# Context pieces written as one run a partition, and the rank table moved to the router's weights

**Profiler page.** The page is one execution under the profiler, slowest core; times in us unless marked ns, Lnnn a source line. Parts: engine busy times, 40 slices in busy tenths (PEclk is TensorE's granted clock), DMA queues, the critical chain, the costliest instruction groups (busy, mean ns, idle before and its releaser), DMA issues.

```text
span 126.8 us, 3234 instructions; the slowest of 8 cores (125.5 to 126.8 us)
## 1 busy us (share of the span) xinstructions
PE 111.7 (88%) x1303; PEld 71.0 (56%) x1303; DVE 71.5 (56%) x249; ACT 55.8 (44%) x177; POOL 22.3 (18%) x34
## 2 busy tenths in 40 slices
PE   5939998998988779797998999949889999999992
PEld 2327675667948656496763593417374324555571
DVE  0114799799557952659646229999724583322310
ACT  3001897999325991359950225260530124222220
POOL 7002756300003049120480100000001000000000
PEclk9995999999999999999999999999999999999999
DMA  2798999998799999930002999999100000000000
GB/s 31 153 216 216 241 282 324 295 318 298 232 355 333 310 327 330 349 133 0 5 0 101 274 287 317 310 289 349 71 0 0 5 0 0 0 0 0 8 0 21
DMA packets 7757, 21.49 MB, mean 169 GB/s; under 512 B 957, under 2 KB 4799, under 8 KB 6335
## 3 DMA queue, kind: packets, MB, share of 16 engines
q1 hardware_dynamic: 7311, 20.63, 52.6%
q10 hardware_dynamic: 432, 0.66, 2.5%
HBM read 21.22 MB, written 0.07 MB: 168 GB/s over the span
## 4 chain that ended last, share of the span: by engine, by line
PE 39%; issue 25%; DVE 21%; DMA 10%; ACT 1%; SPq 1%; POOLq 0%; POOL 0%; DVEq 0%
PE bank L947 11%; DMA arena<-in_ctx_main 10%; PE bank L964 6%; PE bank L621 5%; PE bank L769 4%; PE bank L628 3%; DVE e L1109 3%; PE bank L955 2%; PE bank L661 2%; DVE e L1062 2%; DVE mx L1068 2%; DVE arena L1194 1%; PE bank L737 1%; DVE arena L1238 1%; DVE rw L1104 1%
## 5 line engine op out<-in xcount | busy, mean ns | idle before, releaser
L628 PE MATMUL bank<-idle 128*128 128x512 f16 x110 | 29.5, 405 | 3.4 <-DVE arena L1349 1.7
L628 PEld LDWEIGHTS bank<-idle 128*128 128x128 f16 x110 | 10.8, 106 | 16.1 <-issue 4.6
L469 ACT ACTIVATE e<-e,shift,rinv 128x64 f32<-128x64 f32 x31 | 13.2, 428 | 1.6 <-DVE shift L1075 1.6
L769 PE MATMUL bank<-arena,e 128*64 128x129 f32 x156 | 10.2, 277 | 2.9 <-DVE e L1109 2.1
L769 PEld LDWEIGHTS bank<-arena,e 128*64 128x64 f32 x156 | 8.5, 136 | 4.4 <-DVE e L1109 3.1
L355 POOL TENSOR_TENSOR aqk<-aqk 128x1024 f16<-128x1024 f32 x4 | 8.4, 2130 | 12.4 <-ACT aqk L461 6.3
L605 ACT ACTIVATE arena<-bank 128x256 f32<-128x256 f32 x8 | 3.1, 384 | 15.4 <-PE bank L947 15.4
L1423 DVE SCALAR_TENSOR_TENSOR arena<-arena,bank 128x256 f32<-128x256 f32 x8 | 3.4, 419 | 10.7 <-ACT arena L605 10.7
L621 PE MATMUL bank<-q,arena 128*128 128x64 f16 x234 | 8.0, 193 | 0.7 <-ACT q L445 0.7
L348 POOL TENSOR_TENSOR ln_r<-ln_var,minus_half 128x1 f32<-128x1 f32 x3 | 1.7, 558 | 37.3 <-DVE ln_var L1006 37.3
L621 PEld LDWEIGHTS bank<-q,arena 128*128 128x128 f16 x234 | 7.4, 98 | 1.4 <-ACT q L445 1.0
(11 more groups left out here) (195 smaller groups left out, 221.1 us busy)
## 6 DMA issues: line engine op xcount, KB each, us to landing
gu_early<-in_gu SPq DMA_DIRECT2D x4, 1024.0 KB, 23.0
aqk<-in_aqk SPq DMA_DIRECT2D x1, 2048.0 KB, 16.2
dn_early<-in_dn SPq DMA_DIRECT2D x4, 512.0 KB, 24.2
aqk<-in_gu SPq DMA_DIRECT2D x2, 1024.0 KB, 10.9
arena<-in_gu SPq DMA_DIRECT2D x2, 1024.0 KB, 13.7
arena<-in_ctx_main SPq DMA_DIRECT2D x3, 512.0 KB, 12.5
av<-in_av SPq DMA_DIRECT2D x1, 1024.0 KB, 19.2
wo<-in_wo SPq DMA_DIRECT2D x1, 1024.0 KB, 21.3
```

The costliest lines, as they stand in the source:

```text
L469: ins = act.activation(e32[:, t], e32[:, t], ACT.Exp, scale=rinv[:, t:t + 1], bias=shift[:, t:t + 1], accum_out=sm[:, t:t + 1])
L628: pe.matmul(bank[:, b, :], idle16[:, 0:P], idle16[:], start=True, stop=True)
L769: last = pe.matmul(U[c * N:(c + 1) * N], e32[:, t], X[:, t, c], start=(t == 0), stop=(t == MT - 1))
```

**Starting point.**

| what | before |
|---|---|
| median of three runs | 129.54 us (128.95 to 137.34) |
| profiled execution, its own time | 128.89 us |
| its span, slowest core / all cores | 126.8 us / 125.5 to 126.8 us |
| TensorE busy | 111.7 us, 88% of the span |
| VectorE, ScalarE, GpSimd busy | 71.5, 55.8, 22.3 us |
| the chain that ended last: PE, issue, DVE, DMA | 39%, 25%, 21%, 10% of the span |
| of it, the context loads | 10% of the span |
| loads of 4 context tiles each, issue to landing | 10.4, 12.5, 14.5 us |
| packets of all DMA queues | 7757, 21.49 MB; 4799 under 2 KB |

**Task.**

```python
# x: (8, 64, 256); ctx: (8, 1601, 256); one batch row per core
def reference(x, ctx, ...):
    x = x + slot_attention(layernorm(x), ctx)   # rmsnorm(ctx) -> keys, values; then 3 times:
                                                #   q, softmax over the 64 slots, update, GRU cell
    x = x + cope_attention(layernorm(x))        # 16 heads of 64, contextual positions
    x = x + moe(layernorm(x))                   # 8 experts of 512, the best two of each token
    return x
# the router takes softmax(x @ gate_w) and its two largest; among equal logits the first expert wins
```

**Patch.** The host now lays the twelve whole tiles out with the free columns in place (zeros), so that a piece of four tiles is one run of 4 x 258 floats a partition on both sides, and the load writes the free columns too. The rank table leaves `const`, which is now 256 columns wide, and becomes a third row group of the router's weights `gw`. The order of the loads, the tail's load and all arithmetic on the chip stay.

```diff
-        const = sb("const", [P, 2 * P + E])
+        const = sb("const", [P, 2 * P])
         ident, avg = (const[:, i * P:(i + 1) * P] for i in range(2))
-        rank = const[:, 2 * P:]
...
-        X = arena1[:, 0:MT * C * (P + 1)].rearrange("p (t c n) -> p t c n", t=MT, c=C)
+        ROW = C * (P + 1)
+        X = arena1[:, 0:MT * ROW].rearrange("p (t c n) -> p t c n", t=MT, c=C)
...
-        gw = sb("gw", [P, C, E])
+        gw = sb("gw", [P, C + 1, E])
+        rank = gw[:, C]
...
             for k, (t0, t1) in enumerate(loads):
-                sp.dma_start(X[:, t0:t1, :, 0:P], d["ctx_main"][:, t0:t1]).then_inc(in_X[k], 16)
+                sp.dma_start(arena1[:, t0 * ROW:t1 * ROW], d["ctx_main"][:, t0 * ROW:t1 * ROW]).then_inc(in_X[k], 16)
...
-        "gw": rows(L0_ffn_gate_w),
+        "gw": lay(np.concatenate([rows(L0_ffn_gate_w), rank], axis=1)),
...
-            ctx_main=lay(main.reshape(P, MR, C, P)),
+            ctx_main=lay(np.pad(main.reshape(P, MR, C, P), ((0, 0), (0, 0), (0, 0), (0, 1))).reshape(P, -1)),
```

More of the change, by code:

```diff
@@ L1473 @@
     eye = np.eye(P, dtype=np.float32)
-    const = np.concatenate([
-        eye, same / 2,
-        np.broadcast_to(np.float32(E) - np.arange(E, dtype=np.float32), (P, E))], axis=1).astype(np.float32)
+    const = np.concatenate([eye, same / 2], axis=1).astype(np.float32)
+    rank = np.broadcast_to(np.float32(E) - np.arange(E, dtype=np.float32), (P, 1, E)).astype(np.float32)
     wkv = np.asarray(L0_attn_Wkv)
```

**Forecast.** The prediction took the DMA engines to bound the first 17 us, with the last-ending chain starting at the second context piece. Gains of 0.6 and 0.9 us made 1.5 us off 129.5: 128.0 us expected, range 126.0 to 129.6.

**Effect.** Run time went up by 1.1%.

| what | before | after |
|---|---|---|
| median, four runs each | 129.25 us | 130.25 us |
| ratio, 95% interval | | 1.0108 [1.0061, 1.0155] |
| profiled execution: its own time / span of its slowest core | 128.89 / 126.8 us | 131.41 / 129.4 us |
| packets of all DMA queues | 7757 | 5069 |
| TensorE's first read of `const`, slowest core | 8.72 us | 8.09 us |

The kernel became slower by 1.1%. The last five lines come from the traces of all eight cores; that of the changed kernel is of the slowest of its four executions.

The account below looks back on a forecast made before the run.

Parts of the forecast that it names:

- the context pieces land 1 to 2 us earlier: First 17 us: 1.5 MB of context take some 4.8 instead of 6.5 us, so its pieces land 1 to 2 us earlier.
- the engines were slow there because of the 512-byte runs: First 17 us: busy DMA engines move 237 to 268 GB/s during the context's 512-byte runs, against 328 later with longer ones.
- `const` and `wqk` land earlier and the clock's first fall shrinks: Ahead of the second context piece: both loads land a microsecond sooner; a shorter clock fall may give back another.
- this reaches the end: Later stages, chained through the engines, take the start's shift over whole: 1.5 us off 129.5.
- The 0.6 us of the second piece: First transposes: an earlier second context piece alone gives about 0.6 us, before TensorE's own order binds.
- the 0.9 us of `const` and `wqk`: Start of TensorE: half of two microseconds, one from earlier loads and one from a shorter clock fall, counted as 0.9 us.
- the two forecast terms: Gains at the kernel's start: 0.6 us from the second context piece and 0.9 us from `const`, `wqk` and the clock.
- the clock would only give something back: Query matrix, 3.49 us at a clock fallen to 0.50 after idling: a shorter fall may give back a microsecond.
- longer context runs could take the engines from other loads: Strongest way to no gain: `wqk` and `const` land about a microsecond later, TensorE idles longer, ending at 130.0 us.

**Why the prediction was wrong.**

The prediction gave 128.0 us, 1.5 us off; measured were 130.25 us and a ratio of 1.0108 [1.0061, 1.0155].

The main cause: with the context in long runs, `iw_row` (the input norm's weights, a load of 128 KB that reads one row 128 times, last on ScalarE's queue) reaches VectorE later (median of the cores 12.0 us, before 11.1; slowest core 13.04 us). It scales the query matrix, so on all eight cores the query now waits for it. TensorE, which the earlier `const` and `wqk` had let run ahead, stands idle meanwhile (on the slowest core in three waits of 0.64, 1.28 and 0.99 us), and its granted clock falls to 0.50 for 3 us and more on five of the eight cores. With `iw_row` replicated over the partitions by the host and nothing else altered, the changed kernel took 0.9938 [0.9875, 1.0001] of the time before: the lateness shrinks (median of the cores 10.25 us), and the late fall of the clock is gone from its trace.

**That the context pieces land 1 to 2 us earlier: right, at the low end.** The second piece came 1.0 us sooner by the median of the cores, the third 1.1 us.

**That the engines were slow there because of the 512-byte runs: in the main wrong.** The prediction read this from 237 to 268 GB/s between 7 and 11 us, against 328 later. Over 7 to 10 us the eight cores moved 198 GB/s in the mean with the short runs and 198 with the long ones. With `iw_row` replicated they moved 284 with the short runs and 288 with the long ones. So in this stretch it was the one-row load, which the prediction put at nothing, that kept the engines slow. Only earlier, at 5 to 7 us, did the long runs show: 284 GB/s against 260.

**That `const` and `wqk` land earlier and the clock's first fall shrinks: right.** On the slowest core of each trace `const` was read at 8.09 us instead of 8.72, the product of the query matrix took 1.99 us instead of 3.49, and it was done 2.1 us sooner. By the median of the cores `const` came 0.8 us and the end of the product 0.7 us sooner. 0.9 us had been counted, as the half of two microseconds, which would be 1.0. The remnant of 32 bytes a partition that `const` lost had cost no packet of its own.

**That this reaches the end: the step that failed.** The prediction took `const`, `wqk` and the second context piece for all that the query waits on. The query matrix needs `iw_row` too, which had landed in time before on seven of the eight cores, where the transposes of the second piece ended last. The 0.6 us of the second piece and the 0.9 us of `const` and `wqk` both ran into it: by the median of the cores the query began at 14.9 us, before at 14.8. With `iw_row` replicated and six more fillers on TensorE the ratio was 0.9917 [0.9857, 0.9977], about 1.1 us of 129, but that these are the two forecast terms is not shown. Replicating `iw_row` in the kernel before gave 0.9987 [0.9932, 1.0042], and yet took the average core from 125.1 to 124.3 us, below the 124.6 us of the changed kernel with replicated rows.

**That the clock would only give something back: wrong.** It was taken for a loss that shrinks. A new fall came, from about 16 us on. With ten more fillers around the first transposes the clock stayed at 1.000 on all cores of the trace and the ratio was 1.0006 [0.9963, 1.0049], though VectorE got `iw_row` as late as 12.2 us. So the clock cost about one per cent. How much of the loss it is against the kernel before, whose own falls the fillers might have undone as well, was not measured. The Trainium skill, TensorE: Matmul & The Clock Gate, section "HAM oscillation — how this bites in real kernels", describes a clock that falls while TensorE waits for loads between bursts of work; the slowest core agrees in kind, with a granted clock of 1.00 at 15 to 16 us, 0.02 us of it busy, and 0.50 at 17 to 18, though its waits were shorter than those the section tells of, 1.28 us at most, and the last was for GpSimd.

**That longer context runs could take the engines from other loads: the right way to lose, the wrong loads.** It named `const` and `wqk`, which came sooner; `iw_row` paid. A rival, that it was the loads SyncE now issues earlier (from 6 instead of 12 us), fell: with these held until `iw_row` had landed, it landed no sooner (10.35 us after its issue by the median, 10.3 without the hold) and the ratio was 1.0135 [1.0030, 1.0240].

That `iw_row` is slow for reading one row is shown by the replicated one: 0.06 us a packet among the same long context packets, and 0.24 us without the replication on the slowest core (0.06 to 0.26 us on the eight). What stays open is by what path the long runs delay it. They did so by about 0.9 us from issue to landing (median of the cores) with either kind of row: 10.3 against 9.4 us with one row, 8.6 against 7.75 us with the replicated ones. That more context goes by between two of its packets, 3.6 instead of 2.4 KB on the slowest cores, would fit, but was not tested. Nor is it shown why a one-row load also slows the other queue.

**What to carry to other kernels.**

List every load that the first bounded step needs, and when each lands on each core, before crediting an earlier landing of one of them: the next one is the new bound, and it may get later by the same change. An engine that gets its first inputs sooner only waits longer for the rest, and for TensorE that waiting can cost its clock; a few fillers where the waits lie are worth a try. A small load broadcast from one row can hold its own queue, and slow the other, longer than its bytes tell; here 128 KB replicated in memory were cheaper, in the kernel before as well. And look at all cores, not at the slowest alone: a gain of 0.85 us on the average core hid behind a fall of the clock on the slowest.

**What the hardware showed that was not expected.**

- 128 KB read as one row 128 times took 6.3 to 7.0 us from issue to landing when put ahead of `wqk` on its queue; its packets took 0.17 us each, three times as long as those of SyncE's queue beside them. From 7 to 10 us the engines moved 198 GB/s in the mean of the cores with this load, and 284 to 288 with the same 128 KB replicated in memory, for context runs of 512 bytes and of 4 KB alike.
- Three waits of TensorE of at most 1.3 us each, with transposes and a few fillers between them, were followed by a fall of its granted clock to 0.50 on the slowest core. On one core of the kernel before, a single wait of 2.6 us for a context piece was followed by no fall.
- The core whose clock and landings are worst sets the time: in the trace of the changed kernel cores span 125.4 to 129.4 us, in that of the kernel before 125.5 to 126.8.
